# Second graph layer: attention tiles built as mask times the larger of a row factor and a column factor, by three engines

## What was changed

In the second layer the tile of a head is now the attention weight itself up to a factor of its row that cancels in the softmax: mask x max(row factor, column factor), in float32. The row factors of all 8 heads are made as one 8 x 1024 tile by two activations, and spread over 128 partitions by TensorE into PSUM, one head at a time. 44 of the 64 tiles of a graph are made by one VectorE instruction each, from PSUM. The other 20 are made by ScalarE (relu of the row factor less the column factor, then the column factor added) and GpSimd (times the mask). The values are scaled once, in float32, padded to 32 columns per head, and TensorE multiplies two tiles at a time on four column groups. The result comes out transposed; ScalarE copies it, and small matmuls turn it back, add the pairs up and put in the rows without neighbours; VectorE divides two heads at a time. The splits into bf16 parts, the mask products, the step tiles, the sums over parts and GpSimd's mixing go. The other layers keep their work.

```diff
...
-POOL_SPLIT = 5
 SHIFT, GTOP, QTOP = 40.0, 75.0, 110.0
-ACT_TILES = 6
+FAR = QTOP + SHIFT
+GPS_GROUPS = [0, 2, 1, 2, 1, 2, 2, 0]
+VEC_GROUPS = [NT // 2 - g for g in GPS_GROUPS]
+GPS_BEFORE = [sum(GPS_GROUPS[:h]) for h in range(H1 + 1)]
+VEC_BEFORE = [sum(VEC_GROUPS[:h]) for h in range(H1 + 1)]
...
-        step = maps[:, 0:4, :].rearrange("p t n -> p (t n)").bitcast(BF16).rearrange("p (t n) -> p t n", n=N)
-        sbc = maps[:, 4:6, :]
...
-        sign = parts[:, :, :, :].rearrange("p a b n -> p (a b) n")[:, 0:4, :]
...
-        kview = arena[:, 1, :].bitcast(BF16)
-        r1 = kview[:, 0:NT * H1 * 6 * F1].rearrange("p (t h s r f) -> p t h s r f", h=H1, s=2, r=3, f=F1)
+        vf1 = arena[:, 1, 0:NT * H1 * 32].rearrange("p (t h f) -> p t h f", h=H1, f=32)
+        gam8 = arena[0:H1, 1, NT * H1 * 32:NT * H1 * 32 + N]
+        ctx1 = arena[:, 1, NT * H1 * 32 + N:NT * HALF].rearrange("p (s n) -> p s n", n=HALF)
+        made1 = maps[:, 0:4, :]
+        cut1 = [maps[:, 4 + s, :] for s in range(4)] + [arena[:, 0, s * N:(s + 1) * N] for s in range(4)]
...
-                split_low(H1, F1, r1, v1[:, :, :, :], 0, POOL_SPLIT)
...
                 for h in range(H1):
-                    gp.wait_ge(t_out.sem, t_out.at(b, h + 1))
-                    ts = gat_views(H1, F1)[2]
-                    ta, tb = ts[:, :, h, 0, :], ts[:, :, h, 1, :]
...
-                    mixed.by(gp.tensor_tensor(ta, ta, tb, ALU.add))
+                    for g in range(GPS_GROUPS[h]):
+                        n = GPS_BEFORE[h] + g
+                        for odd in range(2):
+                            t = cut1[2 * (n % 4) + odd]
+                            gp.wait_ge(lifted1.sem, lifted1.at(b, 2 * n + odd + 1))
+                            cut1_ready.by(gp.tensor_tensor(t, t, mask_t[:, 2 * (VEC_GROUPS[h] + g) + odd, :],
+                                                           ALU.mult))
...
                 norm_relu(0)
                 turn_out(hT, 2, 1)
                 act.wait_ge(lin_out.sem, lin_out.at(b, 1))
-                rows(0, 0, sbc[:, 0, :])
-                signs(0, range(4), sbc[:, 0, :], H1, 0)
+                act.wait_ge(bias1_ready.sem, bias1_ready.at(b, 1))
+                act.wait_ge(rows_ps.sem, rows_ps.at(b, 2))
+                capped1.by(act.activation(gam8.rearrange("p (a n) -> p a n", a=2), ps[0:H1, 4:6, :], ACT.Relu,
+                                          bias=bias1[0:H1, 0:1], scale=SLOPE - 1.0))
+                act.wait_ge(capped1.sem, capped1.at(b, 1))
+                gam8_ready.by(act.activation(gam8, gam8, ACT.Exp, bias=bias3[0:H1, 1:2], scale=-1.0))
...
-                weights.by(act.activation(ew[:, :, :, :], arg[:, :, :, :], ACT.Exp))
-                signs(0, range(4, ACT_TILES), sbc[:, 0, :], H1, 0)
-                for h in range(1, H1):
-                    rows(h, 2 * (h % 2), sbc[:, h % 2, :])
-                    signs(h, range(ACT_TILES), sbc[:, h % 2, :], H1, h)
+                weights.by(act.activation(ew[:, 1, :, :], arg[:, 1, :, :], ACT.Exp, bias=cols[:, 1:2],
+                                          scale=SLOPE - 1.0))
+                weights.by(act.activation(vf1[:, :, :, DH1:32],
+                                          arg[:, 0, :, :].unsqueeze(3).broadcast_to([P, NT, H1, 32 - DH1]), ACT.Exp,
+                                          bias=cols[:, 0:1]))
+                act.wait_ge(weights.sem, weights.at(b, 1))
+                minus_q.by(act.mul(ew[:, 0, :, :], ew[:, 1, :, :], -1.0))
+                act.wait_ge(minus_q.sem, minus_q.at(b, 1))
+                def out1(h):
+                    act.wait_ge(pv1.sem, pv1.at(b, 5 * NT // 2 * (h + 1)))
+                    if h >= 2:
+                        act.wait_ge(turned1.sem, turned1.at(b, h - 1))
+                    ctx1_out.by(act.copy(ctx1[:, h % 2, :], ps[:, 4 + h % 2, :]))
+                for h in range(H1):
+                    if GPS_GROUPS[h]:
+                        act.wait_ge(gam_ps.sem, gam_ps.at(b, h + 1))
+                    mine = [(g, odd) for g in range(GPS_GROUPS[h]) for odd in range(2)]
+                    for g, odd in mine:
+                        n = GPS_BEFORE[h] + g
+                        if odd == 0 and n >= 4:
+                            act.wait_ge(pv1.sem, pv1.at(b, 5 * GPS_AT[n - 4] + 5))
+                        over1.by(act.activation(
+                            cut1[2 * (n % 4) + odd].rearrange("p (a n) -> p a n", a=2),
+                            ps[:, 2 * (h % 2):2 * (h % 2) + 2, :], ACT.Relu,
+                            bias=ew[:, 0, 2 * (VEC_GROUPS[h] + g) + odd, h:h + 1]))
+                    for g, odd in mine:
+                        n = GPS_BEFORE[h] + g
+                        t = cut1[2 * (n % 4) + odd]
+                        act.wait_ge(over1.sem, over1.at(b, 2 * n + odd + 1))
+                        lifted1.by(act.activation(t, t, ACT.Identity,
+                                                  bias=ew[:, 1, 2 * (VEC_GROUPS[h] + g) + odd, h:h + 1]))
+                    if h >= 2:
+                        out1(h - 2)
+                out1(H1 - 2)
+                out1(H1 - 1)
                 turn_out(flat(bufd[:, :, :]), 4, 2)
...
+                def factors1():
+                    ve.wait_ge(rows_ps.sem, rows_ps.at(b, 1))
+                    link(ve.tensor_reduce(dmc[0:H1, :], ps[0:H1, 6:8, :], AX.XY, ALU.max))
+                    bias1_ready.by(ve.tensor_scalar(bias1[0:H1, 0:1], dmc[0:H1, 0:1], SLOPE - 1.0, GTOP, ALU.mult,
+                                                    ALU.add))
+                    top_diag.by(ve.tensor_scalar(dmdiag[0:H1, :], ident[0:H1, 0:H1], dmc[0:H1, 0:1], None,
                                                  ALU.mult))
...
+                    ve.wait_ge(lin_ps.sem, lin_ps.at(b, IN1_PS + 1))
+                    gat_out_of_psum(H1, v1, D + 2 * H1)
+                    ve.wait_ge(lin_out.sem, lin_out.at(b, 1))
+                    ve.wait_ge(top_ps.sem, top_ps.at(b, 1))
+                    link(ve.tensor_tensor(arg[:, 0, :, :], sd[:, :, H1:2 * H1],
+                                          ps[:, 6, 0:H1].unsqueeze(1).broadcast_to([P, NT, H1]), ALU.subtract))
+                    args_ready.by(ve.tensor_scalar(arg[:, 1, :, :], arg[:, 0, :, :], -FAR, None, ALU.max))
+                    ve.wait_ge(csum_ps.sem, csum_ps.at(b, 1))
+                    csum_out.by(ve.tensor_copy(csum[0:1, :].rearrange("p (h f) -> p h f", f=32)[:, :, 0:DH1],
+                                               ps[0:1, 7, 0:D].rearrange("p (h f) -> p h f", f=DH1)))
+                    ve.wait_ge(weights.sem, weights.at(b, 2))
+                    vf1_ready.by(ve.tensor_tensor(vf1[:, :, :, 0:DH1],
+                                                  v1[:, :, :].rearrange("p t (h f) -> p t h f", h=H1),
+                                                  vf1[:, :, :, DH1:32], ALU.mult))
...
-                ve.wait_ge(rb_ready.sem, rb_ready.at(b, 2))
+                factors1()
+                def scaled1(p):
+                    ve.wait_ge(turned1.sem, turned1.at(b, 2 * p + 2))
+                    acc = ps[:, 6 + p % 2, :].rearrange("p (k a e f) -> p a k e f", k=HT, a=2, e=2)
+                    rd = rden[:, 4 * HT * (p % 2):4 * HT * (p % 2 + 1)].rearrange("p (a k e) -> p a k e", a=2, e=2)
+                    link(ve.reciprocal(rd, acc[:, :, :, :, DH1]))
+                    out = bufc[:, :, :].rearrange("p (a k) (h f) -> p a k h f", a=2, f=DH1)
+                    for a in range(2):
+                        ins = ve.tensor_tensor(out[:, a, :, 2 * p:2 * p + 2, :], acc[:, a, :, :, 0:DH1],
+                                               rd[:, a, :, :].unsqueeze(3).broadcast_to([P, HT, 2, DH1]), ALU.mult)
+                    hn1_ready.by(ins)
                 for h in range(H1):
-                    ve.wait_ge(rows_out.sem, rows_out.at(b, h + 1))
-                    steps(h, h, sbc[:, h % 2, :])
-                    if h == 0:
-                        g_sums()
-                    else:
-                        t_sums(h - 1)
-                t_sums(H1 - 1)
-                ve.wait_ge(mixed.sem, mixed.at(b, H1))
-                ta = gat_views(H1, F1)[2][:, :, :, 0, :]
-                rd = rden[:, :].rearrange("p (t h) -> p t h", h=H1)
-                marks = [mark(ve.reciprocal(half_of(rd, g), ta[:, g * HT:(g + 1) * HT, :, DH1])) for g in range(2)]
-                for g in range(2):
-                    after(marks[g])
-                    hn1_ready.by(ve.tensor_tensor(
-                        half_of(bufc, g).rearrange("p t (h f) -> p t h f", h=H1),
-                        ta[:, g * HT:(g + 1) * HT, :, 0:DH1],
-                        half_of(rd, g).unsqueeze(3).broadcast_to([P, HT, H1, DH1]), ALU.mult))
+                    ve.wait_ge(gam_ps.sem, gam_ps.at(b, h + 1))
+                    if GPS_GROUPS[h]:
+                        ve.wait_ge(over1.sem, over1.at(b, 2 * GPS_BEFORE[h + 1]))
+                    for g in range(VEC_GROUPS[h]):
```

(174 more changed lines are left out.)

155 lines of the change are left out of this document (23 added, 132 removed).

## The computation

```python
h = jnp.maximum(_layernorm(x, axis=-1), 0.0)
x = x + _L1_gnn_ref(h, adj, adj[None], ...)
...
x_proj = jnp.einsum('bnd,hdf->bhnf', x, W)
e_src = jnp.einsum('bhnf,hf->bhn', x_proj, a_src)
e_dst = jnp.einsum('bhnf,hf->bhn', x_proj, a_dst)
e = jax.nn.leaky_relu(e_src[..., :, None] + e_dst[..., None, :], ALPHA)
beta = jax.nn.softplus(beta_tilde)
e = e + (beta * jnp.log(prior + EPS))[:, None, :, :]
neg_inf = jnp.finfo(e.dtype).min
e = jnp.where(adj[None, None, :, :] > 0, e, neg_inf)
attn = jax.nn.softmax(e, axis=-1)
h = jnp.einsum('bhij,bhjf->bhif', attn, x_proj)
h = h.transpose(0, 2, 1, 3).reshape(B, N, D)
return h @ W_out.T
```

## The kernel as it stood

| what | before |
|---|---|
| median of 3 runs | 3806.13 us (3805.41 to 3807.65) |
| the profiled execution's own time | 3804.66 us |
| its span in the trace | 3802.9 us |
| TensorE (PE) busy | 2761.0 us, 73% |
| TensorE weight loads (PEld) busy | 1267.0 us, 33% |
| VectorE (DVE) busy | 2525.2 us, 66% |
| ScalarE (ACT) busy | 1649.7 us, 43% |
| GpSimd (POOL) busy | 764.5 us, 20% |
| mean granted TensorE clock, share of full speed | 0.848 |

### Its profile

One profiled execution on the slowest core, in us unless ns is written; L12 is line 12 of the kernel. 1 busy time (PEld: TensorE's weight loads), 2 busy tenths in 40 slices (PEclk: granted clock), 3 DMA queues, 4 the chain that ended last, 5 costly groups with the idle time before them and its releaser, 6 DMA issues.

```text
span 3802.9 us, 53767 instructions
## 1 busy us (share of the span) xinstructions
PE 2761.0 (73%) x16837; PEld 1267.0 (33%) x16837; DVE 2525.2 (66%) x7028; ACT 1649.7 (43%) x1861; POOL 764.5 (20%) x626
## 2 busy tenths in 40 slices
PE   2766967679676787678776687866978569685696
PEld 1142342423424234242242423333333333323334
DVE  4776566855668556676567765777657766667664
ACT  1463524635245353364433544335544445344352
POOL 0331013300133001430023301233012320123200
PEclk8887978879788898888988888887988779898698
DMA  3001010010100101001010010100101000010000
GB/s 91 18 4 31 5 45 6 1 34 1 45 6 1 34 1 45 6 1 34 1 45 6 4 32 1 45 6 10 26 1 46 6 16 20 1 45 1 21 14 6
DMA packets 64725, 72.57 MB, mean 19 GB/s; under 512 B 18672, under 2 KB 37744, under 8 KB 64432
## 3 DMA queue, kind: packets, MB, share of 16 engines
q1 hardware_dynamic: 64432, 68.95, 7.6%
HBM read 10.03 MB, written 4.19 MB: 4 GB/s over the span
## 4 chain that ended last, share of the span: by engine, by line
issue 55%; DVE 14%; PE 13%; POOL 9%; ACT 4%; SPq 4%; DMA 0%; DVEq 0%; POOLq 0%; ACTq 0%
SPq L335 4%; DVE maps L926 3%; PE ps L1242 2%; PE ps L1212 2%; PE ps L1256 2%; ACT maps L561 2%; PE ps L1193 2%; PE ps L1202 1%; POOL rstd L405 1%; DVE maps L1101 1%; PE ps L1309 1%; DVE maps L896 1%; POOL arena L460 1%; POOL arena L457 1%; POOL arena L461 1%
## 5 line engine op out<-in xcount | busy, mean ns | idle before, releaser
L1023 DVE CUSTOM_DVE_ANT_0 junk<-ps,block_n 128x512 bf16<-128x512 f32 x1024 | 664.9, 685 | 373.4 <-issue 368.3
L594 ACT ACTIVATE maps<-ps 128x1024 f32<-128x1024 f32 x512 | 522.8, 1024 | 428.6 <-PE ps L1381 426.6
L1360 PE MATMUL ps<-arena 96*128 96x512 bf16 x1024 | 426.3, 420 | 107.6 <-DMA arena<-ones_b 80.7
L548 ACT ACTIVATE parts<-maps,sd 128x1024 bf16<-128x1024 f32 x384 | 412.2, 1138 | 210.4 <-DVE maps L896 204.5
L926 DVE SCALAR_TENSOR_TENSOR maps<-ps,limit_t 128x1024 f32<-128x1024 f32 x256 | 307.7, 1202 | 190.0 <-PE ps L1242 189.8
L405 POOL TENSOR_TENSOR rstd<-mv,neg_half 128x4 f32<-128x4 f32 x96 | 95.7, 1011 | 1627.8 <-DVE mv L772 1627.8
L1379 PE MATMUL ps<-arena 97*128 97x512 bf16 x1024 | 400.2, 391 | 19.1 <-ACT arena L584 18.2
L561 ACT ACTIVATE maps<-maps 128x1024 f32<-128x1024 f32 x256 | 270.6, 1057 | 306.4 <-DVE maps L926 306.4
L1381 PE MATMUL ps<-block_t,neg_ident_b 128*128 128x512 bf16 x1024 | 398.6, 389 | 0.0
L1242 PE MATMUL ps<-arena 128*128 128x512 bf16 (+1 forms) x1024 | 302.7, 425 | 84.4 <-DMA arena<-parts 84.3
L1324 PE MATMUL ps<-arena,maps 128*128 128x102 bf16 x4096 | 253.9, 216 | 112.2 <-DVE maps L899 62.1
(11 more groups left out here) (227 smaller groups left out, 4120.7 us busy)
## 6 DMA issues: line engine op xcount, KB each, us to landing
arena<-parts SPq DMA_DIRECT2D x192, 128.0 KB, 2.4
arena<-parts SPq DMA_DIRECT2D x768, 32.0 KB, 2.0
maps<-in_adj SPq DMA_DIRECT2D x1, 4096.0 KB, 12.8
xin<-in_x SPq DMA_DIRECT2D x8, 512.0 KB, 4.0
arena<-parts SPq DMA_DIRECT2D x64, 64.0 KB, 2.0
out_x<-xr SPq DMA_DIRECT2D x8, 512.0 KB, 3.3
wqkv<-in_L_gnn_w_qkv SPq DMA_DIRECT2D x1, 192.0 KB, 5.0
ffn<-in_L_gnn_w SPq DMA_DIRECT2D x2, 64.0 KB, 3.6
```

What stands on the lines that cost most here:

```text
L548: sign_ready.by(act.activation(sign[:, k % 4, :], src, ACT.Sign, bias=sd[:, jt, nh + h:nh + h + 1]))
L594: p2_ready.by(act.activation(maps[:, n % 4, :].rearrange("p (a n) -> p a n", a=2), ps[:, 2 * (n % 2):2 * (n % 2) + 2, :], ACT.Exp))
L1023: nat_used.by(ve.tensor_tensor_reduce(junk[:, n % 3, :], ps[:, 6 + n % 2, :], block_n[:, it, half * HALF:(half + 1) * HALF], 1.0, -3.0e38, ...
L1360: nat_ps.by(pe.matmul(ps[:, 6 + n % 2, :], stq[0:K2, h, it * P:(it + 1) * P], stk[0:K2, h, half * HALF:(half + 1) * HALF], start=True, sto ...
```

## A guess before measuring

It took VectorE to bound the old second-layer stretch, and four crossing chains the new heads: about 69 us against 79, with the loop starting about 11 sooner, saves about 21 us a graph, 8 x 21 = 170, giving 3636 us (3570 to 3710).

## Timing with the edit

New time over old: 1.029, so slower.

| | before | after |
|---|---|---|
| median of 4 runs each | 3805.88 us (3805.41 to 3807.65) | 3917.32 us (3908.73 to 3930.97) |
| ratio, 95% interval | | 1.029 (1.0272 to 1.0309) |
| span of the profiled execution | 3802.9 us | 3914.1 us |
| TensorE busy | 2761.0 us | 3107.5 us |
| VectorE busy | 2525.2 us | 2300.7 us |

What follows compares the result with a forecast made beforehand.

Steps and rivals of the forecast that it cites:

- the second layer's heads: Second layer, first spread to last divide: four crossing engine chains, followed, take about 69 us against 79.
- its front: Second layer before the heads' loop: row products, copies, exponentials and one scaling replace the splits; loop starts about 11 us sooner.
- The step that failed: Second layer's heads: the old clock of 0.87 at 58 of 79 us busy speaks against a drop to 1.2 GHz.
- The slower path that the prediction named: Heads: TensorE's waits drop it to 1.2 GHz, 61 us become about 115, kernel about 4000 us; slower by over 0.2%: 0.05.
- the small matmuls that turn the heads back: TensorE in the second layer's heads: the small turns take perhaps 12 us a graph.
- the four engines' sums in the prediction: Heads, per graph: VectorE 53 and about 5 us, GpSimd 47, ScalarE 42 and 5 of copies, TensorE 61.
- VectorE's tile: Heads: VectorE makes 44 tiles of PSUM by bf16 mask at 1.202 us each, 53 us.
- GpSimd's: Heads: GpSimd makes 20 tiles at 2.36 us each, 47 us.
- The forecast of how the engines cross: Heads: VectorE waits for ScalarE's PSUM reads, TensorE takes GpSimd's tiles in order, four VectorE tiles may stand unused; about 69 us.
- The rival: Theory C of the experiments, on the heads: handing over between engines sets the pace, whatever TensorE's clock; no chance given.

## Review

### Why the prediction was wrong

The prediction said that the second layer's heads would go from 79 to about 69 us and its front would lose 11, saving 21 us a graph: 3636 us. The kernel took 3917 us, 2.9% slower than before.

**The main cause: TensorE became the bound of the heads, and ran them at a mean granted clock of 0.70.** The new heads use matmuls that contract 8 rows (the spreads of the row factors) and 1 row (the mean put in for nodes without neighbours). In the heads of the second graph TensorE was busy 101 of 104 us, partly at 1.2 GHz, even in stretches that followed uninterrupted work. Letting both kinds contract 128 rows, with zero weights for the added ones and the same result, took the kernel to 3662 us, the clock in the heads to 0.93 and the heads to 74.5 us. The spreads alone widened, with the same 1.98 us for one at full clock, gave 3780 us and a clock of 0.87; there it is the clock alone. The one-row matmuls alone widened gave 3767 us and 0.75. Of the 255 us that both gave, 64 are by estimate a lower price at the same clock (below), and the rest is the clock. Why the chip lowers the clock at few contracted rows, no run shows.

**The step that failed** is the one that dismissed a low clock: "The clock of 0.87 at 58 of 79 us busy speaks against it". It took for granted that the new work would be granted the clock of the old. The matmuls of the old heads contracted 128 rows, and kept full clock over 12 us in which TensorE was busy for only 8.12; the new ones do not, and TensorE fell to 1.2 GHz while busier than before. The slower path that the prediction named had a lower clock in it, but all through the heads and for the wrong reason, TensorE's waits. It gave 115 us for the heads and 4000 us in all; 104 us were measured, with 3 us of waits.

The Trainium skill, "TensorE: Matmul & The Clock Gate", section "What's actually happening", lets the clock follow how busy TensorE has been. By that, heads busy 101 of 104 us would run near full clock; the rows show 0.70, and the measurement decides. Its section "Why this matters for your kernels" has a matmul of 32 contracted rows take the time of one of 128. The trace agrees for 8 rows at the same clock (1.98 us for a head's spread with 8 or 128 rows), and shows that the clock is another matter.

**One term was mis-sized:** the small matmuls that turn the heads back were put at 12 us a graph. A part of a turn takes 0.92 us at full clock, 32 parts 29 us, and so TensorE's work at full clock was 34 us of products, 15 of spreads and 29 of turns, 78 us instead of 61. TensorE was the longest of the four engines' sums in the prediction already, 3 us above VectorE's 58; at 78 it stands 20 above, and above the 69 us forecast for the whole loop. So of the 35 us a graph by which the heads were missed, about 9 are this price and the other 26 mostly the clock (an estimate from these sums). A row of the kernel before would have warned of it: its third layer has one-row matmuls too, of 129 columns, at 22.1/128 = 0.17 us a record. At that price the 128 records a graph of the new ones alone would take 22 us, an estimate; they took 201.7/8 = 25.

```profile
L1467 PE MATMUL ps<-csum,empty_row 1*128 1x129 f32 x128 | 22.1, 338 | 7.8 <-DVE v L720 7.5 <-DVE csum L1093 0.4
```

Widening the one-row matmuls brought a part to 0.67 us at the same clock, 21 us a graph. The Trainium skill, "TensorEngine Tiling (Array Packing)", section "Key Properties", says that a change of tiling mode drains TensorE. If one contracted row means another mode than 128, a turn that goes from one to the other and back at each part is a case where that would cost; the 0.25 us fit this, but no run took the change of mode by itself, and why the wider matmul is faster stays open. Left out altogether, the 64 one-row matmuls gave back 36 us a graph (3631 us).

**What was right:** the front, 17.8 for 30.9 us, a gain of 13 us where 11 were forecast; VectorE's tile, 1.21 for 1.20 us; GpSimd's, 2.13 for 2.36 us, a little less. The forecast of how the engines cross came near once TensorE could keep up: without the one-row matmuls and with wide spreads the heads took 66 us, where 69 were forecast. That bears it out only in part, as TensorE had 56 us of work there and 61 in the forecast. And the helpers were no burden: with 8 instead of 20 tiles made by ScalarE and GpSimd the kernel took 3974 us.

The rival, that waits between the engines set the time, is thereby out as the main cause. Whether the clock's loss by few rows depends also on the columns in use was not tried.

### What to carry to other kernels

Price a TensorE stage twice: by its matmuls at full clock, and again at half clock if it will hold matmuls that contract a few rows; being busy does not keep the clock up. Where such matmuls have a place in a hot loop, first let them contract all 128 partitions with zeros in the rest, which changes neither result nor count and gave 255 of 3917 us here (8-row and 1-row matmuls, the only ones tried), or take them out of the loop. A tiny matmul between large ones is not priced by its columns: read a row of its own kind, start to start.

### What the runs showed that was not expected

- TensorE fell to 1.2 GHz in the midst of uninterrupted work. It was busy 12.00 us from 716 to 728, and the granted clock went from 1.00 over 0.75 to 0.50; from 764 to 768 it was busy 4.00 us at 1.00 again. With the spreads contracting 128 rows, the clock of the heads rose from 0.70 to 0.87, although the added rows had weights of zero: it was enough to contract them.
- At the same full clock a turn's part of one 64-column and two 32-column matmuls took 0.92 us with one contracted row in the latter and 0.67 us with 128: the wider matmul is the faster one here.
- 64 matmuls of one row and 32 columns a graph cost 36 us, 0.56 us each, with the 8-row spreads beside them, and (3662.4 - 3578.8)/8 = 10.5 us, 0.16 us each, when they were 128 rows wide and the clock was up.
